# Half of the source records of a graph network ordered by one-hot products on TensorE during the first gather, instead of by GpSimd's transfers after it

## The diff under test

The records of the last 416 columns (of 800; a column holds the records of 125 edges, one on each partition) are no longer written by GpSimd. In each of the first gather's 52 turns eight columns are ordered. For each column ScalarE (seven of eight; VectorE the eighth) makes a one-hot matrix of 125x832 of the slot's tile, in ScalarE's case by an absolute value and a Relu; VectorE makes the 125x256 of the slot's partition, multiplied by two numbers that hold the record's contents; and TensorE adds their products, four of 416 columns, into four PSUM banks that stay open through all turns. So the gather's own products use two banks for four tiles, the node steps two others, and pairs of tiles wait for each other. Before the turns VectorE packs the contents, after them it unpacks the sums and adds them to the records that GpSimd had written (loaded by one transfer at the start, stored back by one at the end, both on SP's queue).

```diff
--- before.py
+++ after.py
-SPLIT = (0, 5, 12, 12, SCHUNKS // 2)
+SPLIT = (0, 5, 12)
+SORTED = 2 * SC * SPLIT[-1]
+MULT = EPT - SORTED
+MPT = MULT // TURNS
+BANK = TILES // 2
+SPARE = D + 2
+LOW = 2048
...
+            sp.wait_ge(keyed_merged, 1)
+            sp.dma_start(recs[:, :, :].rearrange("p t w -> p (t w)"), VIEW[1]).then_inc(merge_dma, 16)
             record_chunks(0)
-            scatter_chunks(1, SPLIT[2], SPLIT[4])
+            sp.wait_ge(keyed_merged, 2)
+            sp.dma_start(VIEW[1], recs[:, :, :].rearrange("p t w -> p (t w)")).then_inc(merge_dma, 16)
+            sp.wait_ge(merge_dma, 32)
...
             gather(0, t_rel, 0, D)
-            scatter(1, SPLIT[2], SPLIT[4])
             stored(0)
...
+                if k == 1:
+                    ch.step(V.tensor_copy(slot_hi, hi[:, SORTED:EPT]))
+                    ch.step(V.tensor_copy(slot_lo, slot.bitcast(I32)[:, SORTED:EPT]))
+                    ch.wait()
...
+            for par in range(2):
+                dve.wait_ge(q[f"st{par}"], 16 * NB + 16)
+            to_, loc_ = (recs[0:EPP, SORTED:EPT, i].rearrange("p (c m) -> p m c", m=MPT) for i in range(2))
+            value = pieces.rearrange("p m (c v) -> p m c v", v=2)
+            to_low, to_high = pieces_i[:, :, 0:TURNS], pieces_i[:, :, TURNS:2 * TURNS]
+            ch.step(V.tensor_scalar(to_low, to_, LOW - 1, None, ALU.bitwise_and))
+            ch.step(V.tensor_scalar(to_high, to_, 11, None, ALU.arith_shift_right))
+            ch.wait()
+            ch.step(V.tensor_copy(value[:, :, :, 0], to_low))
+            ch.step(V.scalar_tensor_tensor(out=value[:, :, :, 1], in0=to_high, scalar=256.0, in1=loc_.bitcast(F32),
+                                           op0=ALU.mult, op1=ALU.add))
+            ch.wait()
+            ch.step(V.tensor_scalar(value[:, :, :, 1], value[:, :, :, 1], 1.0, None, ALU.add))
+            ch.wait()
+            dve.sem_inc(keyed_merged, 1)
...
+                if L == 0:
+                    bank = ps[j % 4 // 2][:, j % 2 * D:(j % 2 + 1) * D]
+                dve.wait_ge(summed[L], T + 2 - (j % 2 if L == 0 else 1))
...
+            def one_of_lo(c, m):
+
+                T = c * MPT + m
+                dve.wait_ge(sorted_, T + 1)
+                V.scalar_tensor_tensor(out=of_lo[m % 2], in0=lane[0:EPP, :].unsqueeze(1).broadcast_to([EPP, 2, P]),
+                                       scalar=slot_lo[:, bass.ds(T, 1)],
+                                       in1=pieces[:, m, bass.ds(c * 2, 2)].unsqueeze(2).broadcast_to([EPP, 2, P]),
+                                       op0=ALU.is_equal, op1=ALU.mult).then_inc(lo_made, 1)
+
+            def one_of_hi(c, m):
+
+                T = c * MPT + m
+                dve.wait_ge(sorted_, T + 1)
+                V.tensor_scalar(is_hi[m % 2], numbers, slot_hi[:, bass.ds(T, 1)], None, ALU.is_equal).then_inc(hi_dve, 1)
+
+            def merge():
+
+                packed, low = from_sort
+                words, locs = (recs[:, :, i].rearrange("p (s n) -> p s n", s=4) for i in range(2))
+                locs = locs.bitcast(F32)
+                dve.wait_ge(merge_dma, 16)
+                dve.wait_ge(sorted_, MULT + 3)
+                for h in range(2):
+                    two = slice(2 * h, 2 * h + 2)
+                    to_low, key = (ps[4 + 2 * v + h][:, 0:BANK].rearrange("p (s n) -> p s n", s=2) for v in range(2))
+                    ch.step(V.tensor_copy(packed[:, two, :], key))
+                    ch.step(V.tensor_tensor(words[:, two, :], words[:, two, :], to_low, ALU.add))
+                ch.wait()
+                ch.step(V.tensor_scalar(low, packed, 255, None, ALU.bitwise_and))
+                ch.step(V.tensor_scalar(packed, packed, 8, None, ALU.arith_shift_right))
+                ch.wait()
+                ch.step(V.tensor_tensor(locs, locs, low, ALU.add))
+                ch.step(V.scalar_tensor_tensor(out=words, in0=packed, scalar=float(LOW), in1=words, op0=ALU.mult, op1=ALU.add))
+                ch.wait()
+                dve.sem_inc(keyed_merged, 1)
...
                             make_hot(L, c * BODY + j, j, c)
+                        if L == 0 and j < BODY and j % 2 == 0:
+                            one_of_lo(c, j // 2)
+                            if j // 2 == MPT - 1:
+                                one_of_hi(c, j // 2)
...
+                    if L == 0 and j == 9:
+                        merge()
...
+                A.activation(is_hi[m % 2], numbers, ACT.Abs, scale=-1.0, bias=slot_hi[:, bass.ds(T, 1)]).then_inc(apart, 1)
+                act.wait_ge(apart, c * (MPT - 1) + (m + 1))
+                A.activation(is_hi[m % 2], is_hi[m % 2].bitcast(F32), ACT.Relu, scale=-1.0, bias=ones[0:EPP, 0:1]).then_inc(hi_act, 1)
...
+                with act.Fori(0, NODE) as c:
+                    for m in range(MPT - 1):
+                        one_of_hi(c, m)
+                with act.Fori(NODE, TURNS) as c:
+                    load_node(HALF[0], c)
+                    i = c - NODE
+                    for m in range(MPT - 1):
+                        one_of_hi(c, m)
+                        if m == 1:
+                            deviation(0, i, 0, "var", "std")
+                        if m == 3:
+                            start_sum(0, i, 0, node_block())
+                        if m == 4:
...
+            act.wait_ge(keyed_merged, 1)
+            act.wait_ge(consts, 17)
+            node_steps_and_sort()
...
+            def add_nothing(start):
+
+                nothing = b2h[64:P, 0, 0:P]
+                for bank in range(4):
+                    last = T_.matmul(ps[4 + bank][:, 0:BANK], nothing, weh[64:P, 0:BANK], start=start, stop=not start)
+                return last
+
+            def sort_start():
+
+                pe.wait_ge(q["gate"], NB + 1)
+                pe.wait_ge(nothing_ready, 1)
+                add_nothing(True).then_inc(sorted_, 2)
+
+            def sort_column(c, m):
+
+                T = c * MPT + m
+                if m == MPT - 1:
+                    pe.wait_ge(hi_dve, c + 1)
+                else:
+                    pe.wait_ge(hi_act, c * (MPT - 1) + (m + 1))
+                pe.wait_ge(lo_made, T + 1)
+                for bank in range(4):
+                    half = slice(bank % 2 * BANK, (bank % 2 + 1) * BANK)
+                    last = T_.matmul(ps[4 + bank][:, 0:BANK], of_lo[m % 2][:, bank // 2, :], is_hi[m % 2][:, half],
+                                     start=False, stop=False)
+                last.then_inc(sorted_, 1)
...
-                        pe.wait_ge(done[L], c * BODY + j + (1 + BODY - 4))
+                        if L > 0:
+                            pe.wait_ge(done[L], c * BODY + j + (1 + BODY - 4))
+                        elif j % 2 == 0:
+                            pe.wait_ge(done[L], c * BODY + j + (2 + BODY - 4))
                         rows_of = weighted[:, j % U, :] if L == 0 else onehot[:, j % U, :]
-                        T_.matmul(ps[j % 4][:, 0:width], rows_of, G[:, j % U, 0:width],
-                                  start=True, stop=True).then_inc(summed[L], 1)
+                        to = ps[j % 4 // 2][:, j % 2 * D:(j % 2 + 1) * D] if L == 0 else ps[j % 4][:, 0:width]
+                        T_.matmul(to, rows_of, G[:, j % U, 0:width], start=True, stop=True).then_inc(summed[L], 1)
+                        if L == 0 and j % 2 == 1:
+                            sort_column(c, j // 2)
...
+                if L == 0:
+                    add_nothing(False).then_inc(sorted_, 1)
```

More of the change, by code:

```diff
@@ L49 @@
 assert (E + LASTB * (P - 1)) * (TURNS - NODE + 1) <= LASTB * P * BODY * TURNS
+assert MULT == MPT * TURNS and MPT * 2 == BODY and N <= 8 * LOW
 assert TILES * P >= E + USED * (P - 1) and TILES % BODY == 0 and EPT % (2 * SC) == 0
@@ L119, in program @@
         recd = early[0:EPP, :].bitcast(I32).rearrange("p (t w) -> p t w", w=RW)
-        recs = sb("recs", [P, EPT, SW], I32)
+        recs = sb("recs", [P, TILES, SW], I32)
         scat = sb("scat", [EPP, 2, SC * RW], I32)
@@ L183, in program @@
         HTh, HTl = sb("HTh", [P, 2, 2 * D], R32), sb("HTl", [P, 2, 2 * D], R32)
+        slot_hi = onehot[:, :, :].rearrange("p s n -> p (s n)")[0:EPP, 0:MULT]
+        slot_lo = onehot[:, :, :].rearrange("p s n -> p (s n)")[0:EPP, MULT:2 * MULT]
+        pieces = G[0:EPP, :, SPARE:SPARE + 2 * TURNS]
+        pieces_i = G[0:EPP, :, SPARE + 2 * TURNS:SPARE + 4 * TURNS].bitcast(I32)
+        numbers = attr[:, :, :].rearrange("p s n -> p (s n)")[0:EPP, 0:TILES]
+        is_hi = [h[0:EPP, :, :].rearrange("p s n -> p (s n)")[:, 0:TILES] for h in (HTh, HTl)]
+        of_lo = [attr2[0:EPP, 2 * i:2 * i + 2, :, :].rearrange("p t h n -> p t (h n)") for i in range(2)]
+        from_sort = [G[:, 4 * h:4 * h + 4, SPARE:SPARE + TILES // 4].bitcast(I32) for h in range(2)]
         msg = st
@@ L204, in program @@
         scattered = [[sem(f"scattered{k}{i}") for i in range(2)] for k in range(2)]
```

(56 more changed lines are left out.)

## The program it belongs to

```python
def _L0_gnn_ref(h, norm, weight, gate_weight, src, dst, rel_type):
    all_msg = jnp.einsum('nf,rfo->rno', h, weight)
    msg = all_msg[rel_type, src] * norm
    ...
    agg = jax.ops.segment_sum(msg, dst, num_segments=n_nodes)
    return jax.nn.relu(agg)

def _L1_gnn_ref(x, edge_index, W, b):
    h = jnp.einsum('nd,od->no', x, W) + b
    row, col = (edge_index[0], edge_index[1])
    msgs = h[col]
    out = jax.ops.segment_sum(msgs, row, num_segments=h.shape[0])
    return out
...
x = _layernorm(x + _L0_gnn_ref(x, edge_weight1, ..., src, dst, edge_type_16), axis=-1)
x = _layernorm(x + _L1_gnn_ref(x, edge_index, L1_gnn_W, L1_gnn_b), axis=-1)
x = _layernorm(x + _L2_gnn_ref(...), axis=-1)
x = _layernorm(x + _L3_gnn_ref(...), axis=-1)
```

## Baseline

| what | value |
|---|---|
| time, median of three runs | 7733.22 us (7726.76 to 7734.43) |
| profiled execution, its own time | 7729.34 us |
| span of its trace | 7727.6 us |
| busy: PE, DVE, ACT, POOL | 5415.4 us (70%), 4394.5 us (57%), 1767.5 us (23%), 5029.3 us (65%) |
| POOL's writes of source records, all | 951.6 us in 800 transfers, 1190 ns each |
| mean granted clock of TensorE | 0.801 |

### One profiled run, no edit

The page is one execution under the profiler, slowest core; times in us unless marked ns, Lnnn a source line. Parts: engine busy times, 40 slices in busy tenths (PEclk is TensorE's granted clock), DMA queues, the critical chain, the costliest instruction groups (busy, mean ns, idle before and its releaser), DMA issues.

```text
span 7727.6 us, 126813 instructions
## 1 busy us (share of the span) xinstructions
PE 5415.4 (70%) x22602; PEld 3743.3 (48%) x22602; DVE 4394.5 (57%) x11913; ACT 1767.5 (23%) x3253; POOL 5029.3 (65%) x5181
## 2 busy tenths in 40 slices
PE   6999466666000466667999999999876767666665
PEld 3444234344000234334988888888644444344443
DVE  7700366665000365665777777777656666566666
ACT  3545111111000000001433333333211211133332
POOL 0477777777777777776444444444477777677775
PEclk9999687787555788887999999999866767676766
DMA  6454344444100344445555455555433333444444
GB/s 175 143 159 149 78 113 113 113 112 105 6 3 3 87 118 119 118 119 116 143 134 133 131 133 133 133 133 133 106 109 112 112 111 112 94 117 118 118 118 96
DMA packets 806729, 865.04 MB, mean 112 GB/s; under 512 B 582365, under 2 KB 627251, under 8 KB 794021
## 3 DMA queue, kind: packets, MB, share of 16 engines
q0 software_dynamic: 251904, 656.71, 31.7%
q1 hardware_dynamic: 498374, 60.19, 5.4%
q10 hardware_dynamic: 56412, 147.72, 5.1%
HBM read 713.27 MB, written 148.72 MB: 112 GB/s over the span
## 4 chain that ended last, share of the span: by engine, by line
PE 35%; issue 17%; POOL 15%; DMA 14%; DVE 9%; DVEq 6%; SPq 2%; POOLq 0%; ACT 0%; ACTq 0%
PE ps L1357 16%; POOL r_src L426 11%; PE ps L1439 6%; DVEq L755 4%; DMA arena<-t_h,rec 3%; PE ps L1450 3%; POOL arena L450 3%; DVE acc L788 3%; DMA arena<-t_rel,rec 3%; DMA rec<-r_dst 2%; DMA arena<-t_x,rec 2%; DMA arena<-t_y,rec 2%; DVE onehot L781 2%; PE ps L1416 2%; PE ps L1375 1%
## 5 line engine op out<-in xcount | busy, mean ns | idle before, releaser
L1357 PE MATMUL ps<-arena,onehot 128*128 128x256 f32 (+1 forms) x4992 | 2000.0, 527 | 1637.1 <-DMA arena<-t_h,rec 739.7
L1357 PEld LDWEIGHTS ps<-arena,onehot 128*128 128x128 f32 x4992 | 1103.6, 250 | 2461.7 <-issue 1593.2
L788 DVE TENSOR_TENSOR acc<-acc,ps 128x256 f32 (+1 forms) x3328 | 1400.1, 421 | 1213.2 <-PE ps L1357 1156.5
L450 POOL DMA_INDIRECT arena<-t_pg,rec x832 | 815.3, 980 | 1016.7 <-DMA rec<-r_dst 413.6
L426 POOL DMA_INDIRECT r_src<-scat x800 | 951.6, 1190 | 517.8 <-issue 509.6
L781 DVE TENSOR_SCALAR onehot<-lane,rec 128x128 f32<-128x128 f32 x2496 | 745.5, 311 | 898.7 <-DMA rec<-r_src 615.6
L450 POOL DMA_INDIRECT arena<-t_y,rec x832 | 796.4, 957 | 292.2 <-issue 194.8
L450 POOL DMA_INDIRECT arena<-t_rel,rec x832 | 793.7, 954 | 282.9 <-issue 214.7
L450 POOL DMA_INDIRECT arena<-t_h,rec x832 | 791.9, 952 | 266.3 <-issue 216.3
L450 POOL DMA_INDIRECT arena<-t_x,rec x832 | 794.2, 955 | 262.7 <-issue 161.8
L1357 PE MATMUL ps<-arena,early 128*128 128x256 f32 x1664 | 647.5, 519 | 452.8 <-DMA arena<-t_rel,rec 237.2
(11 more groups left out here) (184 smaller groups left out, 8338.7 us busy)
## 6 DMA issues: line engine op xcount, KB each, us to landing
t_rel<-arena ACTq DMA_DIRECT2D x98, 1024.0 KB, 4.1
rec<-r_dst SPq DMA_DIRECT2D x1664, 3.0 KB
early<-in_edge_attr SPq DMA_DIRECT2D x832, 32.0 KB
arena<-t_rel,rec POOLq DMA_INDIRECT x832
arena<-t_h,rec POOLq DMA_INDIRECT x832
arena<-t_pg,rec POOLq DMA_INDIRECT x832
arena<-t_x,rec POOLq DMA_INDIRECT x832
arena<-t_y,rec POOLq DMA_INDIRECT x832
```

Source lines behind the costliest of these rows:

```text
L450: pool.indirect_dma_start(out=G[:, s, 0:width], out_offset=None, in_=table, in_offset=bass.IndirectOffsetOnAxis(ap=r[:, column:column + 1] ...
L788: V.tensor_tensor(a, a, bank[:, 0:width], ALU.add).then_inc(done[L], 1)
L1357: T_.matmul(ps[j % 4][:, 0:width], rows_of, G[:, j % U, 0:width], start=True, stop=True).then_inc(summed[L], 1)
```

## Measured

New time over old: 0.9448, so faster.

The kernel after the change takes 7304.49 us (median of four runs, 7303.02 to 7307.99) against 7733.34 us: a ratio of 0.9448, with a 95% interval of 0.9431 to 0.9464. The profiled execution took 7307.99 us, its span is 7306.2 us.

A forecast was written before the change was run, and what follows sets the result against it. TensorE was to become the first gather's limit at about 25.5 us a turn. The sum was -585 (stage removed) + 15 (packing) + 275 (longer turns), about -295 us, giving 7440 us, between 7310 and 7580.

The forecast's parts named there:

- the stage's length: Between the first two gathers: only GpSimd works, some 630 us on the path that sets the end; the change removes 585 us.
- the last node steps, the merge and the store and reload: Between the first two gathers: what remains of the 630 us after the change, put at 45 us.
- packing and its wait: At the start of the kernel: packing the contents and waiting for it cost about 15 us.
- the turn: First gather: TensorE becomes the limit at about 25.5 us a turn; 5.3 us more over 52 turns, plus 275 us.
- the price of the products: First gather, TensorE: 32 added products of 416 columns at 364 to 470 ns each, 11.6 to 15 us a turn.
- The rest of TensorE's price: First gather: TensorE's existing 13.1 us of work a turn, counted beside the added products for 24.7 to 28.1 us.
- a rising clock: First gather: TensorE needs somewhat less than 24.7 to 28.1 us if the granted clock, 0.79, rises with the work.
- The way to slower that I named: First gather: TensorE's 7.1 us of waiting stay unfilled, a turn takes 35.2 us, 7943 us in all; slower had chance 0.06.

## Afterwards

### Why the change made the kernel faster, and by more than I forecast

The main cause of the gain: a stage in which only GpSimd worked, 631.1 us between the last transfer of the first gather and the first of the second, became a gap of 30.7 us (-600.4 us), and the first gather, which took up the work, became only 167.9 us longer. Start and remainder added 3.3 and 7.8 us. Most of the 7.8 us lie in the third gather (1892.0 us before, 1899.4 us after), which took 1892.8 to 1902.0 us in the six kernels of the experiments, none of which changes that gather; so they can't be told from its spread.

- I forecast that the stage's length lies wholly on the path that sets the end and that 585 us of it would go. That was right: 600.4 us went. I had put the last node steps, the merge and the store and reload at 45 us, and they took 30.7 us. The merge runs while the last node rows go through TensorE.
- That packing and its wait would cost 15 us at the start was too much: 3.3 us. Most of the new preparation lies beside GpSimd's last writes, which end at about 854 us in both kernels.
- The step that failed is the turn. I forecast that TensorE would become the limit, with 24.7 to 28.1 us of work in a turn of about 25.5 us, and so +275 us; it was +167.9 us, and TensorE isn't the limit. Its work is 17.3 us a turn of 24.0 us (579.11 of 800 us, from 1100 to 1900 us). That the turn came out near my 25.5 us is chance, since most of what lengthened it is waiting. Behind it stands a term that was sized wrong, the price of the products. I had taken the mean duration of a product as the time that it occupies the engine: 364 to 470 ns for 416 columns, 11.6 to 15 us for 32. Products in a row overlap. In the kernel after, four ordered products begin at 1518.96 us and the next tile's at 1519.82 us, so one starts 215 ns after another at a granted clock of 1.00 (1518 to 1523 us), and over both levels of the clock all 32 are busy for 9.4 us a turn (315.6 us in 800 us). The trace before already showed it. In the stage of the third gather, also at a granted clock of 1.00, products of 256 columns have a duration of 0.28 us and start 0.11 to 0.13 us apart (start, length, what):

```profile
4000.07 0.28 PE L1439 MATMUL ps<-w2h,HTh 128*128 128x256 f32 x1
4000.18 0.28 PE L1439 MATMUL ps<-w2l,HTh 128*128 128x256 f32 x1
4000.30 0.29 PE L1439 MATMUL ps<-w2h,HTl 128*128 128x256 f32 x1
```

  Starts 119 ns apart (twelve from 4000.07 to 4001.50 us) scaled to 416 columns give 193 ns, 6.2 us for 32: about half of the low end of my price, though less than the 9.4 us that came. The Trainium skill has the rule (TensorE: Matmul & The Clock Gate, section "Wait — 56ns, not 53.3ns?"): back to back at full clock, products start their column count over 2.4 GHz plus about 2.5 ns apart, an estimate of 109 ns for 256 columns and 176 ns for 416. The traces have 119 and 215 ns, 9% and 22% more, so the rule holds in kind and is somewhat low here.
- The rest of TensorE's price was also too high, since the gather's own products became faster: 416 ns each instead of 513 ns, as the granted clock rose from 0.79 to 0.92, and they were busy for 9.6 us a turn instead of 12.2 us. I had named a rising clock and given it no term in the sum.
- So most of the 167.9 us is not TensorE's work. The first five turns, with all the ordering and no node steps, take 19.4 to 20.5 us, GpSimd's pace; the other 47 take about 24 us, because of an order of hand-offs. ScalarE copies transposed node rows before it makes the sixth column's matrix, and waits 1.84 us for TensorE to transpose; TensorE then waits 2.01 us for the matrix. GpSimd in turn waits for VectorE to add finished products before it gathers on: 175.3 us in 800 us, against 40.2 us before the change. With this copy placed one column later, and nothing else changed, the kernel took 7191.64 us and the gather 1110.2 us, GpSimd's wait fell to 81.2 us, and ScalarE's wait before the copy from 62.6 to 0.4 us: that one place in the order costs 115.8 of the 167.9 us.
- Behind it stand two smaller hand-offs whose worth is seen mostly once it is gone. VectorE's load of block numbers before the first matrix of a turn, moved alone, changed nothing (7304.24 us); moved together with the copy, the kernel took 7164.81 us and the gather 1097.2 us. Removing ScalarE's second table load alone gave 10 us (7294.27 us); with all three changes the kernel took 7143.22 us, and the gather 1073.7 us. So the three orders together account for 152.3 of the 167.9 us, with all of TensorE's products in place.
- What stays open is the last 15.6 us, and how much each edit would be worth in another order. Leaving out half the ordered products gave 7304.14 us, no gain at all, but the granted clock fell from 0.92 to 0.78 in that run and took most of the saved time back (TensorE busy 16.6 us a turn instead of 17.3); so that run by itself is no proof that TensorE's work is free.
- The way to slower that I named, TensorE's idle time staying on top of its new work (7943 us), did not come. The idle time did stay, 6.5 us a turn instead of 7.1 us, but on top of 17.3 us, not of 28.

### What to carry to other kernels

To price added matrix products, take the distance of their starts in a run of back-to-back ones at the clock that will be granted, or the engine's busy time divided by their count where nothing else runs between; not the mean duration of a group, which contains a latency that the next product hides. When work is spread over several engines in a loop, look for the engine that stands before an operation whose input comes from further down the loop: with every engine below 75% busy, such a place set the turn here, and moving one copy by one column gave 113 us. A wait that is shortened while another ends right behind it gives nothing (loading VectorE's block numbers later, alone: 7304.24 us against 7304.49 us), and can give its part later: try such edits together, after the longest knot is untied.

### What the runs showed of the hardware

The granted clock made TensorE's work elastic in both directions. With the ordering added it rose from 0.79 to 0.92 in the first gather (1100 to 1900 us) and the old products took 416 ns instead of 513; with half of the added products left out it fell to 0.78 and the same products took 482 ns. The clock was also low after a wait: in the kernel after, TensorE stood 3.24 us for the first matrix of a turn until 1508.10 us, the granted clock from 1508 to 1513 us was 0.66, and four ordered products took 1.85 us there and 1.02 us from 1513 to 1520 us, at 1.00. With only the copy of the node rows placed later the clock was 0.91, with only the block numbers loaded later 0.94, and with these two and one table load fewer a turn 0.98. The Trainium skill tells of this (TensorE: Matmul & The Clock Gate, section "What's actually happening"): the throttled state is the default and activity releases it. The traces agree: from 2000 to 2500 us of the kernel before, where TensorE did nothing, the granted clock was 0.50, the lower of its two levels (1.2 and 2.4 GHz).

The table loads of ScalarE hung on which function comes first in a loop's body. In the kernel after, with the absolute value first and the square root later, each turn with node steps had two loads of 1283 ns; with a tiny square root put at the head of the turn, one. The Trainium skill says (ScalarE activation tables: per-element evaluation and per-set limits, section "What a function is on this engine") that two functions of one set need no switch, and functions of different sets lie one load of 1283 ns apart; the trace has that figure, 43.6 us for 34 loads.
